# Table stages of a graph network unrolled with two buffers, and score expansions of the attention passes spread over the group

## What was changed

The loops of the two table stages are written out for the 25 blocks, with two buffers of `h`, `hT`, `psT` and `psY`; the rows and turns of block b + 1 come ahead of the product of block b. In the attention tables ScalarE instead of VectorE copies `psY` to the rows, and VectorE's products and reductions of neighbouring blocks are interleaved. In the attention passes the expansion of a group's scores is split: the main part of each super goes between the scatters of the group two before, the extra blocks go ahead of the next group's scatters and end with a product of zeros that raises a new semaphore `ready`. ScalarE makes the message columns right after the weights, ahead of the extra one-hots. The operands `none` (zeros) and the two-buffer declarations are left out of the cut diff.

```diff
...
@@ -2092,34 +2092,44 @@
 
                 @block.scalar
                 def _(act):
-                    with act.Fori(0, NB) as b:
-                        act.wait_ge(S["hT_ps"], START + b)
-                        normed(act, h[:, :], b).then_inc(S["h"], 1)
+                    def norm_block(b):
+                        act.wait_ge(S["hT_ps"], START + max(b - 1, 0))
+                        normed(act, h[:, b % 2, :], b).then_inc(S["h"], 1)
+
+                    norm_block(0)
+                    for b in range(NB):
+                        if b + 1 < NB:
+                            norm_block(b + 1)
                         act.wait_ge(S["hT_ps"], START + b + 1)
-                        act.wait_ge(S["y"], START + b)
-                        nc.scalar.copy(hT[:, :, :].rearrange("p a c -> p (a c)"), psT[:, :]).then_inc(S["hT"], 1)
+                        act.wait_ge(S["y"], START + max(b - 1, 0))
+                        nc.scalar.copy(hT[:, b % 2, :, :].rearrange("p a c -> p (a c)"), psT[b % 2][:, 0:2 * P]).then_inc(S["hT"], 1)
 
                 @block.vector
                 def _(dve):
                     dve.wait_ge(S["w_in"], 16 * 4)
-                    with dve.Fori(0, NB) as b:
+                    for b in range(NB):
                         dve.wait_ge(S["y"], START + b + 1)
-                        nc.vector.tensor_tensor(r[:, block_of(b), :].squeeze(1), psY[:, :], bias[:, :],
+                        nc.vector.tensor_tensor(r[:, block_of(b), :].squeeze(1), psY[b % 2][:, :], bias[:, :],
                                                 ALU.add).then_inc(S["rows"], 1)
 
                 @block.tensor
                 def _(pe):
+                    def turn(b):
+                        pe.wait_ge(S["h"], START + b + 1)
+                        pe.wait_ge(S["hT"], START + max(b - 1, 0))
+                        for c in range(2):
+                            last = nc.tensor.transpose(psT[b % 2][:, c * P:(c + 1) * P], h[:, b % 2, c * P:(c + 1) * P], ident[:, :])
+                        last.then_inc(S["hT_ps"], 1)
+
+                    turn(0)
                     pe.wait_ge(S["w_in"], 16 * 4)
-                    with pe.Fori(0, NB) as b:
-                        pe.wait_ge(S["h"], START + b + 1)
-                        pe.wait_ge(S["hT"], START + b)
+                    for b in range(NB):
+                        if b + 1 < NB:
+                            turn(b + 1)
+                        pe.wait_ge(S["hT"], START + b + 1)
+                        pe.wait_ge(S["rows"], START + max(b - 1, 0))
                         for c in range(2):
-                            last = nc.tensor.transpose(psT[:, c * P:(c + 1) * P], h[:, c * P:(c + 1) * P], ident[:, :])
-                        last.then_inc(S["hT_ps"], 1)
-                        pe.wait_ge(S["hT"], START + b + 1)
-                        pe.wait_ge(S["rows"], START + b)
-                        for c in range(2):
-                            last = nc.tensor.matmul(psY[:, :], hT[:, c, :], w[:, c, :], start=(c == 0), stop=(c == 1))
+                            last = nc.tensor.matmul(psY[b % 2][:, :], hT[:, b % 2, c, :], w[:, c, :], start=(c == 0), stop=(c == 1))
                         last.then_inc(S["y"], 1)
 
     def finish_edge_mlp():
...
@@ -2206,16 +2216,28 @@
                         act.wait_ge(S["low"], START + 1)
                         nc.scalar.activation(r[:, :, 0:D], r[:, :, 0:D], ACT.Exp).then_inc(S["low_exp"], 1)
                         act.wait_ge(S["elu"], START + 1)
-                    with act.Fori(0, NB) as b:
-                        act.wait_ge(S["hT_ps"], START + b)
+                    def take_block(b):
+                        act.wait_ge(S["hT_ps"], START + max(b - 1, 0))
                         if elu_source:
-                            nc.scalar.copy(h[:, :].rearrange("p (h c) -> p h c", h=H3),
+                            nc.scalar.copy(h[:, b % 2, :].rearrange("p (h c) -> p h c", h=H3),
                                            sums[:, block_of(b), :, :].squeeze(1)).then_inc(S["h"], 1)
                         else:
-                            normed(act, h[:, :], b).then_inc(S["h"], 1)
+                            normed(act, h[:, b % 2, :], b).then_inc(S["h"], 1)
+
+                    def copy_rows(b):
+                        act.wait_ge(S["y"], START + b + 1)
+                        nc.scalar.copy(r[:, block_of(b), 0:D].squeeze(1), psY[b % 2][:, 0:D]).then_inc(S["rows"], 1)
+
+                    take_block(0)
+                    for b in range(NB):
+                        if b + 1 < NB:
+                            take_block(b + 1)
                         act.wait_ge(S["hT_ps"], START + b + 1)
-                        act.wait_ge(S["y"], START + b)
-                        nc.scalar.copy(hT[:, :, :].rearrange("p a c -> p (a c)"), psT[:, :]).then_inc(S["hT"], 1)
+                        act.wait_ge(S["y"], START + max(b - 1, 0))
+                        nc.scalar.copy(hT[:, b % 2, :, :].rearrange("p a c -> p (a c)"), psT[b % 2][:, 0:2 * P]).then_inc(S["hT"], 1)
+                        if b > 0:
+                            copy_rows(b - 1)
+                    copy_rows(NB - 1)
 
                 @block.vector
                 def _(dve):
@@ -2230,36 +2252,49 @@
                         dve.wait_ge(S["low_exp"], START + 1)
                         v.scalar_tensor_tensor(sums, wide, -1.0, sums, ALU.add, ALU.add).then_inc(S["elu"], 1)
                         dve.wait_ge(S["elu"], START + 1)
-                    with dve.Fori(0, NB) as b:
-                        link.turn()
-                        dve.wait_ge(S["y"], START + b + 1)
-                        v.tensor_copy(r[:, block_of(b), 0:D].squeeze(1), psY[:, :]).then_inc(S["rows"], 1)
+                    def weigh(b):
                         dve.wait_ge(S["rows"], START + b + 1)
+                        dve.wait_ge(S["alphas"], START + max(b - 1, 0))
                         for n in range(2):
-                            last = v.tensor_tensor(prod[:, n, :], r[:, block_of(b), 0:D].squeeze(1), asd[:, n, :], ALU.mult)
-                        link(last)
+                            last = v.tensor_tensor(prod[:, b % 2, n, :], r[:, block_of(b), 0:D].squeeze(1), asd[:, n, :], ALU.mult)
+                        last.then_inc(S["weighed"], 1)
+
+                    def reduce(b):
+                        dve.wait_ge(S["weighed"], START + b + 1)
                         for n, dest in enumerate((r[:, block_of(b), D:GAT_W], dst_alpha[:, block_of(b), :])):
                             last = v.tensor_reduce(dest.squeeze(1),
-                                                   prod[:, n, :].rearrange("p (h c) -> p h c", h=H3), AX.X, ALU.add)
+                                                   prod[:, b % 2, n, :].rearrange("p (h c) -> p h c", h=H3), AX.X, ALU.add)
                         last.then_inc(S["alphas"], 1)
-                        dve.wait_ge(S["alphas"], START + b + 1)
+
+                    for b in range(NB):
+                        weigh(b)
+                        if b > 0:
+                            reduce(b - 1)
+                    reduce(NB - 1)
+                    dve.wait_ge(S["alphas"], START + NB)
+                    hold(dve, held)
                     link.turn()
                     link(v.tensor_copy(dst_split[:, :, 0, :], dst_alpha[:, :, :]))
                     link(v.tensor_tensor(dst_split[:, :, 1, :], dst_alpha[:, :, :], dst_split[:, :, 0, :].bitcast(F32), ALU.subtract))
 
                 @block.tensor
                 def _(pe):
+                    def turn(b):
+                        pe.wait_ge(S["h"], START + b + 1)
+                        pe.wait_ge(S["hT"], START + max(b - 1, 0))
+                        for c in range(2):
+                            last = nc.tensor.transpose(psT[b % 2][:, c * P:(c + 1) * P], h[:, b % 2, c * P:(c + 1) * P], ident[:, :])
+                        last.then_inc(S["hT_ps"], 1)
+
+                    turn(0)
                     pe.wait_ge(S["w_in"], 16 * 3)
-                    with pe.Fori(0, NB) as b:
-                        pe.wait_ge(S["h"], START + b + 1)
-                        pe.wait_ge(S["hT"], START + b)
+                    for b in range(NB):
+                        if b + 1 < NB:
+                            turn(b + 1)
+                        pe.wait_ge(S["hT"], START + b + 1)
+                        pe.wait_ge(S["rows"], START + max(b - 1, 0))
                         for c in range(2):
-                            last = nc.tensor.transpose(psT[:, c * P:(c + 1) * P], h[:, c * P:(c + 1) * P], ident[:, :])
-                        last.then_inc(S["hT_ps"], 1)
-                        pe.wait_ge(S["hT"], START + b + 1)
-                        pe.wait_ge(S["rows"], START + b)
-                        for c in range(2):
-                            last = nc.tensor.matmul(psY[:, :], hT[:, c, :], w[:, c, :], start=(c == 0), stop=(c == 1))
```

(88 more changed lines are left out.)

## The computation

```python
# layer 2: edge network, 100,000 edges
src, dst = edge_index[0], edge_index[1]
ei = jnp.concatenate([x[src], edge_attr], axis=-1)
core = jnp.maximum(ei @ W1 + b1, 0.0) @ W2 + b2
gate = jax.nn.sigmoid(ei @ Wg + bg)
agg = jax.ops.segment_sum(gate * core, dst, num_segments=x.shape[0])
...
# layer 3: two attention layers, 8 heads of 32
def gat_conv(x, src, dst, W, a_src, a_dst, b):
    h = (x @ W).reshape(N, HEADS, HEAD_DIM)
    alpha_s = jnp.einsum('nhc,hc->nh', h, a_src)
    alpha_d = jnp.einsum('nhc,hc->nh', h, a_dst)
    e = alpha_s[src] + alpha_d[dst]
    e = jnp.where(e > 0, e, NEG_SLOPE * e)
    m = jax.ops.segment_max(e, dst, num_segments=N)
    ex = jnp.exp(e - m[dst])
    denom = jax.ops.segment_sum(ex, dst, num_segments=N)
    alpha = ex / (denom[dst] + 1e-16)
    msg = h[src] * alpha[:, :, None]
    out = jax.ops.segment_sum(msg, dst, num_segments=N)
    return out.reshape(N, HEADS * HEAD_DIM) + b
...
h = jnp.maximum(_layernorm(x, axis=-1), 0.0)
x = x + _L2_gnn_ref(h, edge_index, edge_attr_64, ...)
h = jnp.maximum(_layernorm(x, axis=-1), 0.0)
x = x + _L3_gnn_ref(h, edge_index, ...)      # gat_conv, elu, gat_conv
```

## The kernel as it stood

| | before |
|---|---|
| time, median of 3 runs | 8188.58 us (8185.54 to 8192.03) |
| profiled execution, its own time | 8196.05 us |
| its span | 8194.2 us |
| PE / PEld busy | 5858.9 / 4403.7 us |
| DVE busy | 5134.9 us |
| ACT busy | 2727.8 us |
| POOL busy | 4601.8 us |
| mean granted TensorE clock | 0.828 |

### Its profile

How to read it: one execution, slowest core, us unless ns; L and a number is a source line. 1 busy time by engine, 2 the same in 40 slices (tenths; PEclk the granted TensorE clock), 3 DMA queues, 4 the chain that set the end, 5 groups by cost and what they waited for, 6 DMA issues and landing times. The chain is left out here.

```text
span 8194.2 us, 116510 instructions
## 1 busy us (share of the span) xinstructions
PE 5858.9 (72%) x25212; PEld 4403.7 (54%) x25213; DVE 5134.9 (63%) x9537; ACT 2727.8 (33%) x6027; POOL 4601.8 (56%) x4782
## 2 busy tenths in 40 slices
PE   3878787857366666689898898945667765677775
PEld 1446666645144445366666666624555553566664
DVE  4239999964433333577777777765666666567676
ACT  0125555533100001244444444432333332333332
POOL 0027777730277775276676766715666660766663
PEclk9988989878577777899999999966777776677777
DMA  3258888880133333244444444414444441544443
GB/s 115 110 169 263 260 261 260 261 207 5 48 105 105 105 105 78 92 123 121 120 126 120 123 122 123 123 36 135 138 136 131 139 135 37 162 143 147 146 147 95
DMA packets 440470, 1101.12 MB, mean 134 GB/s; under 512 B 102512, under 2 KB 177365, under 8 KB 439479
## 3 DMA queue, kind: packets, MB, share of 16 engines
q0 software_dynamic: 249344, 763.23, 33.2%
q1 hardware_dynamic: 190636, 333.56, 12.5%
HBM read 1014.51 MB, written 81.94 MB: 134 GB/s over the span
## 5 line engine op out<-in xcount | busy, mean ns | idle before, releaser
L779 POOL DMA_INDIRECT st_rows<-g_table,st_stage_idx x1632 | 1553.6, 952 | 783.4 <-issue 468.0
L2616 PE MATMUL st_psM<-st_msg,st_hot 128*128 128x273 f32 x3264 | 927.5, 447 | 152.5 <-issue 110.2
L886 POOL DMA_INDIRECT st_rows<-kv_table,st_stage_idx x832 | 839.1, 1008 | 347.2 <-issue 244.1
L1586 POOL DMA_INDIRECT st_rows<-p_table,st_stage_idx x816 | 799.8, 980 | 261.6 <-issue 161.8
L779 POOL DMA_INDIRECT st_rows<-h_table,st_stage_idx x816 | 776.3, 951 | 244.5 <-issue 236.9
L2616 PEld LDWEIGHTS st_psM<-st_msg,st_hot 128*128 128x128 f32 x3264 | 708.7, 221 | 329.8 <-issue 126.4
L1762 PE MATMUL st_psC<-st_w,st_rT 128*128 128x256 f32 x3264 | 815.6, 393 | 0.5 <-DVE st_whole L1669 0.5
L1762 PEld LDWEIGHTS st_psC<-st_w,st_rT 128*128 128x128 f32 x3264 | 587.8, 190 | 383.3 <-ACT st_rT L1718 205.3
L1659 DVE TENSOR_TENSOR st_pre<-st_psP,st_rows 128x512 f32<-128x512 f32 x816 | 524.1, 684 | 413.7 <-PE st_psP L1756 284.7
L1522 PE MATMUL st_psM<-st_rows,st_hot 128*128 128x256 f32 x1632 | 502.5, 477 | 378.8 <-DMA st_rows<-h_table,st_stage_idx 196.2
L1595 POOL TENSOR_TENSOR st_msg<-st_whole,st_msg 128x512 fp32r<-128x512 f32 x408 | 562.8, 1379 | 356.0 <-ACT st_msg L1722 351.2
(11 more groups left out here) (404 smaller groups left out, 11239.4 us busy)
## 6 DMA issues: line engine op xcount, KB each, us to landing
st_dst_row<-in_dst_row SPq DMA_DIRECT2D x310, 512.0 KB, 5.7
kv_table<-st_rows_out SPq DMA_DIRECT2D x25, 1560.0 KB, 5.6
st_ea<-in_ea SPq DMA_DIRECT2D x103, 256.0 KB, 2.7
st_rows<-g_table,st_stage_idx POOLq DMA_INDIRECT x1632
st_pens<-pen_table SPq DMA_DIRECT2D x208, 72.0 KB
st_rows<-kv_table,st_stage_idx POOLq DMA_INDIRECT x832, 5.0
st_rows<-h_table,st_stage_idx POOLq DMA_INDIRECT x816
st_rows<-p_table,st_stage_idx POOLq DMA_INDIRECT x816, 3.5
```

Of the source, the lines that this page charges most:

```text
L779: pool.indirect_dma_start(out=rows[:, slot, j, :], out_offset=None, in_=table, in_offset=bass.IndirectOffsetOnAxis(ap=stage_idx[:, g, u * ...
L886: pool.indirect_dma_start(out=rows[:, slot, j, :], out_offset=None, in_=kv_table, in_offset=bass.IndirectOffsetOnAxis(ap=stage_idx[:, g, u ...
L1586: pool.indirect_dma_start(out=rows[:, u * SLOTS + j, :], out_offset=None, in_=p_table, in_offset=bass.IndirectOffsetOnAxis(ap=stage_idx[:, ...
L2616: last = nc.tensor.matmul(out[:, 0:MSG_W], onehots[:, j, :], msg[:, u, j, :], start=(j == 0), stop=(j == SLOTS - 1))
```

## Timing with the edit

Faster: a run takes 2.3% less time than it did.

The changed kernel takes 7998.56 us (median of 8 runs, 7992.46 to 8008.33) against 8190.31 us for the kernel before in the same comparison (8 runs): ratio 0.9766, 95% interval 0.9755 to 0.9777, so 192 us or 2.3% faster. The profiled spans are 7995.6 and 8194.2 us, a difference of 198.6 us.

A forecast was written before the change was run, and what follows sets the result against it. The prediction took GpSimd's gathers to bound the attention passes and TensorE the double-buffered table stages: 8,189 minus 75 (passes) minus 50 (tables) is 8,064 us, so 8,065 us was expected, range 7,985 to 8,140.

The forecast's parts named there:

- the two mechanisms that it argued: Attention passes: scatter starts sooner by reordering expansions and columns, 75 us; table stages: two buffers shorten each block, 50 us.
- GpSimd sets the pace, and only its late time can be won: Attention passes: GpSimd's gathers, 30 us per group, set the time; only its waits for VectorE's message product can be won.
- 110 us for each pass: Attention passes: GpSimd's winnable waiting for the message product, about 110 us per pass, 220 in both.
- The scatter starts late behind the expansions and the columns, and 40% of the late time goes: Attention passes: TensorE's scatter can start some 4.5 us sooner without an extra block; 35 to 40 us per pass, 75 both.
- the slower rival of the prediction: Attention passes: nearly every late group has an extra block, one-hot 1.5 us later; 72 us lost, 8,210 us; slower 0.05.
- TensorE sets 2.2 to 2.3 us per block in the tables, 50 us won: Table stages: with two buffers TensorE's products and transposes set the block time, saving 0.7 us times 75 blocks, 50 us.

## Afterwards

### Why the prediction was right, and what in it was not

The forecast was 8,065 us (7,985 to 8,140) as 75 us from the attention passes plus 50 us from the table stages. The kernel went from 8190.3 to 7998.6 us, 192 us faster: the direction and the range held, both terms were too small, and most of the passes' gain came by another way than argued. By the two mechanisms that it argued, the change is worth about 103 us, 86 in the tables and 17 in the passes, which would give 8,087 us (an estimate from the runs). That too is in the range; that the time came so near to its lower end is owed to some 88 us that no step of the forecast held.

**The main cause is two things of about equal size.** The written-out, double-buffered table stages save 86 us (24 + 30 + 32). Some 88 us more were won in the first attention pass because ScalarE's loop there came to lie elsewhere in its program. With the table stages changed alone the kernel took 8015.7 us against 8189.5, and the first pass, whose source was untouched, fell from 1301 to 1213 us. With eight useless copies on ScalarE ahead of that loop and no other change it took 8104.8 us; with 256 clears there 8193.0 us, as before. In the kernel before, ScalarE stood still for about 8 us (up to 9.1) at each return to the loop head, 119.6 us in 15 times, with the message columns that the scatter waits for right behind; with the copies 4.6 us were left. In the changed kernel the head of the first pass runs 0.2 us after the branch, against 2.7 us and a second gap of 6 us behind it before.

**GpSimd sets the pace, and only its late time can be won: right.** In the first pass its waits for the message product fell from 197.8 to 103.0 us, and the pass got 95.3 us shorter. But the late time was priced as 110 us for each pass from rows of the second one. The second had 105.3 us of it, the first 197.8. This step failed: one pass was taken to stand for the other because both have the same source. The total of all gathers' idle time in the page (783.4 us, of which 468.0 was issue) leaves over 300 us, which didn't fit twice 110 and should have sent me to the first pass.

**The scatter starts late behind the expansions and the columns, and 40% of the late time goes: the mechanism is there, its size was a quarter to a third.** TensorE's reordering alone gave 26 us while the gap was still there (8163.3 us). With the gap gone by the tables, the rest of the change (expansions spread, columns ahead of the extra one-hots) gives the difference between 8015.7 and 7998.6 us, 17 us, where 75 were forecast; by pass it is 7 us in the first (1213.2 to 1206.0) and 14 in the second (1140.2 to 1125.9). The timeline after, a group with an extra block:
```profile
6099.85 1.15 ACT L2538 ACTIVATE st_xhotrow<-st_dst_row,minus_node 128x1024 fp32r<-128x1024 int32 x1 [2.90 <-issue]
...
6102.44 1.87 PE L2633 MATMUL st_psE<-dst_split,st_xhotrow 128*128 x8 [7.38 <-ACT st_xhotrow L2539]
...
6104.38 9.04 PE L2660 MATMUL st_psM<-st_msg,st_hot 128*128 128x273 f32 x32
```
TensorE is idle 7.4 us for the extra one-hot, though the first messages were ready at 6099.2, 5.2 us before the scatter; over the first pass these waits come to 150.2 us in 24 times, against 92.7 us in 23 before. So in the groups with an extra block much of the work that was moved away from ahead of the scatter was replaced by waiting, as the slower rival of the prediction had it (nearly every late group has an extra block, whose one-hot comes later), only without its loss. What each kind of group gained wasn't measured apart.

**TensorE sets 2.2 to 2.3 us per block in the tables, 50 us won: the direction right, the term mis-sized, 86 us.** The prediction added TensorE's products and transposes of a block. In the edge stage the step fell from 2.94 to 1.94 us (46.5 over 24): TensorE's products take 1.88 us of it and overlap with the transposes, it is busy for 46.8 of 47 us, and its granted clock was 1.00 before and 0.99 after. In attention TensorE's durations were taken from rows at a granted clock of 0.69, a stretch in which the lower level of 1.2 GHz rules for much of the time, and would not stay so. After, the four products of a block took 1.03 us where before they took 2.04, and TensorE repeats every 1.08 us:
```profile
6751.54 1.03 PE L2297 MATMUL st_psY<-st_w,st_hT 128*128 128x256 f32 x4
6752.41 0.38 PE L2286 MATMUL st_psT<-ident,st_h 128*128 128x128 f32 x2
6752.63 1.03 PE L2297 MATMUL st_psY<-st_w,st_hT 128*128 128x256 f32 x4
```
VectorE, with its products every 1.52 us (6751.06, 6752.58, 6754.10), is what sets the end now, not TensorE, which has nothing left to do from 6763 us on while VectorE works until 6776. With the loops written out but one buffer kept, 37 of the 86 us were already won, and the clock was 1.00 there. TensorE was at the lower level, 0.50, while it stood idle in the elu ahead of the second table (6712 to 6727 us), and at 1.00 from 6745 to 6760 us, where it was busy without a break. The Trainium skill ("TensorE: Matmul & The Clock Gate", section "Part 1: The HAM clock gate") says that the slow state is the default and activity releases it; these rows agree. Why the clock stayed at 1.00 with the loops written out and one buffer (123 instructions of TensorE in 43 us), and not before (136 in 65 us), isn't shown.

**Left open.** Whether the change would keep its time if its own ScalarE code were shifted wasn't tried. It has the columns away from the loop head, where a wait for the maximum follows anyway. In its second pass a slow return is hidden there: the head ran 3.0 us after the branch at 7103.4, and the first instruction on ScalarE behind it waited for VectorE until 7113.6 us. Whether the gap of 8 us would be hidden too, and moving the columns so have been enough without the shift, isn't shown, since the kernel with just the columns moved also shifted the head. In the second pass a gap of about 3 us per return was there with the old order of the columns in all kernels but the one with the table loops written out and one buffer, and without it that pass was 2 us shorter, which is within the noise. Why these gaps cost nothing there, while in the first pass 115 us less of them made the pass 91 us shorter (with the eight copies), is argued from the wait of the scatter and not measured group by group.

### What to carry to other kernels

Compare two passes of the same source in the profile before pricing one: a difference between them that no data explains is a find. When an edit moves code, look at the first instruction behind each hardware loop's head for idle time put down to "issue", and ask whether another engine waits for what stands behind it: gaps of 8 us cost 88 us in one pass, gaps of 3 us nothing that could be measured in the other. A handful of useless instructions ahead of the loop tests it in one run, and a second length of padding guards against a shift that happens to change nothing. Durations read while TensorE's clock is low are no price for the time after a change that fills its gaps.

### What the runs showed of the hardware

A return to the head of a long loop on ScalarE left it idle for 0.4 us (first pass with 8 copies ahead; both passes with the table loops written out), about 3 us (second pass of before) or 7 to 9 us (first pass of before), for the same instructions. In the case shown above the first instruction at the head ran 2.7 us after the branch, and the first message column 6.0 us after that. The long case came and went with the place of the code: gone with a shift of 8 instructions, there again with 256. With it 75 more packets of about 8.2 KB went through the instruction queue in one execution, and the whole kernel was 85 us, 1.0%, slower.

TensorE's products of one block of an attention table (four, 128x256) took 2.04 us where the granted clock of the stretch was 0.69, and 1.03 us where it was 1.00.
